# Attention B's stack at four rows per index, copied from two queues, and a new order of SyncE's setup loads

### Which function is being tuned?

```python
xn = layernorm(x)
# A
q, k, v = heads(xn @ Wq + bq), heads(xn @ Wk + bk), heads(xn @ Wv + bv)
A = softmax(causal(q @ k.T / sqrt(8))) @ v @ Wm + bm
# B
h = rmsnorm(xn, w_ln1)
q = h @ Wq;  ckv = h @ Wkva;  latent, k_rope = ckv[..., :16], ckv[..., 16:]
kv = latent @ Wkvb                                # nope keys, and the values
q, k = [q_nope, rope(q_rope)], [kv, rope(k_rope)]
y = xn + softmax(causal(q @ k.T / 8)) @ kv @ Wo
out = x + A + y + shared(rmsnorm(y, w_ln2)) + top2_experts(rmsnorm(y, w_ln2))
```

### What does the change do?

An index of B's stack gets a fourth row, whose weights and table entries are zero; the rows fill 64 partitions less one in each half, and the maximum's row becomes row 63, one of the zero rows. qsB is zeroed once by GpSimd, since the copies leave every fourth row alone. Of the six copies of a stack SyncE issues the three of half 0 and ScalarE the three of half 1: for batch 0 at the end of ScalarE's setup, for the later ones at slot 0 of the round, between two exps. In the setup, SyncE issues A's first copies behind WoN, Wm and sel (semaphore d_wo), and the other ten loads (d_w[3], now 160) behind those copies. The diff, cut to its core:

```diff
-MAX_B = 48
+MAX_B = 63
+ROWS_B = 4
...
-        kcs = tables[0:112, 3 * S:5 * S].rearrange("p (x t) -> p x t", x=2)
+        kcs = tables[:, 3 * S:5 * S].rearrange("p (x t) -> p x t", x=2)
...
-        wkk = sb("wkk", [128, 2, 224], F32R)
+        wkk = sb("wkk", [128, 2, 256], F32R)
...
-        kt_ = sb("kt_", [112, 2, S])
+        kt_ = sb("kt_", [128, 2, S])
...
-            e.tensor_tensor(ks2[s][0:112, :], kt_[:, 0], ks1[s][0:112, :].bitcast(F32), ALU.subtract).then_inc(s_ks, 1)
+            e.tensor_tensor(ks2[s][:], kt_[:, 0], ks1[s].bitcast(F32), ALU.subtract).then_inc(s_ks, 1)
...
-        copies_b = [(k, i) for k in range(3) for i in range(2)]
+        sync_b, act_b = ([(k, i) for k in range(3)] for i in range(2))
+        COPIES_B = len(sync_b) + len(act_b)
...
             s = b % 2
             w.wait_ge(s_pb2, b + 1)
-            if b >= 2:
+            if b < 2:
+                w.wait_ge(s_qz, b + 1)
+            else:
                 w.wait_ge(s_ex, unit(1, b - 2, 5) + 1)
             for k, i in copies:
-                e.dma_start(qsB[s][64 * i + k:64 * i + MAX_B:3].bitcast(F32), pB[:, k, i].bitcast(F32)).then_inc(done, 16)
+                e.dma_start(qsB[s][64 * i + k:64 * i + 64:ROWS_B].bitcast(F32), pB[:, k, i].bitcast(F32)).then_inc(done, 16)
...
-                    t = e.transpose(bk[:, MAX_B * i:MAX_B * i + MAX_B], kt_[0:MAX_B, 0, 128 * i:128 * i + 128], ident[0:MAX_B, 0:MAX_B])
+                    t = e.transpose(bk[:, 64 * i:64 * i + 64], kt_[0:64, 0, 128 * i:128 * i + 128], ident[0:64, 0:64])
...
@@ scalar, end of the setup @@
             prep_nope(0)
             prep_rot(0)
+            stack_b(e, w, 0, act_b, d_br[0])
@@ scalar, in a round, behind exp_unit @@
                     if k == 0 and soon:
                         prep_x(n2)
+                    if k == 0 and body and n1 < NB:
+                        stack_b(e, w, n1, act_b, d_br[n1 % 2])
@@ gpsimd, setup @@
             e.memset(qsA[0][:].bitcast(F32), 0.0).then_inc(s_k1[0], 1)
+            e.memset(qsB[0][:].bitcast(F32), 0.0).then_inc(s_qz, 1)
             stats(0)
...
             e.memset(qsA[1][:].bitcast(F32), 0.0).then_inc(s_k1[1], 1)
+            e.memset(qsB[1][:].bitcast(F32), 0.0).then_inc(s_qz, 1)
@@ sync @@
-            for dst, src in ((raw3, I["WoN"]), (wmA[:], I["Wm"]), (crow[:], I["bm"].broadcast_to([128, 128])), (selw, I["sel"]),
+            for dst, src in ((raw3, I["WoN"]), (wmA[:], I["Wm"]), (selw, I["sel"])):
+                e.dma_start(dst, src).then_inc(d_wo, 16)
+            stack_a(e, w, 0, sync_a, d_ar[0])
+            for dst, src in ((crow[:], I["bm"].broadcast_to([128, 128])),
                              (cbs[0][:].rearrange("p (e i) -> p e i", e=8), I["Wg"].rearrange("e c i -> c e i")), (th[1][:, 0:64], I["sWg"][0]),
...
                 e.dma_start(dst, src).then_inc(d_w[3], 16)
-            stack_a(e, w, 0, sync_a, d_ar[0])
-            stack_b(e, w, 0, copies_b, d_br[0])
+            stack_b(e, w, 0, sync_b, d_br[0])
...
-                        stack_b(e, w, n2, copies_b, d_br[n2 % 2])
+                        stack_b(e, w, n2, sync_b, d_br[n2 % 2])
```

More of the change, by code:

```diff
@@ L149, in build @@
         d_br = [sem(f"d_br{i}") for i in range(2)]
-        d_a0 = sem("d_a0")
+        d_a0, d_wo = sem("d_a0"), sem("d_wo")
         d_c = [sem(f"d_c{i}") for i in range(2)]
@@ L184, in build @@
         s_half, s_ksi, s_wa, s_wb, s_sa = (sem(n) for n in ("s_half", "s_ksi", "s_wa", "s_wb", "s_sa"))
-        s_bv, s_end = sem("s_bv"), sem("s_end")
+        s_bv, s_qz, s_end = sem("s_bv"), sem("s_qz"), sem("s_end")
         s_v, s_g = sem("s_v"), sem("s_g")
@@ L197, in build @@
         stage = pB[:].rearrange("p k a t -> p (k a t)").bitcast(F32)
-        sx, skk = stage[:, 0:512], stage[:, 512:736]
+        sx, skk = stage[:, 0:512], stage[:, 512:768]
         w1, w2 = cols[:, 2:3], cols[:, 3:4]
@@ L318, in stack_b @@
             w.wait_ge(s_pb2, b + 1)
-            if b >= 2:
+            if b < 2:
+                w.wait_ge(s_qz, b + 1)
+            else:
                 w.wait_ge(s_ex, unit(1, b - 2, 5) + 1)
             for k, i in copies:
-                e.dma_start(qsB[s][64 * i + k:64 * i + MAX_B:3].bitcast(F32), pB[:, k, i].bitcast(F32)).then_inc(done, 16)
+                e.dma_start(qsB[s][64 * i + k:64 * i + 64:ROWS_B].bitcast(F32), pB[:, k, i].bitcast(F32)).then_inc(done, 16)
         def wait_b(w, b):
-            w.wait_ge(d_br[b % 2], 16 * len(copies_b) * (b // 2 + 1))
+            w.wait_ge(d_br[b % 2], 16 * COPIES_B * (b // 2 + 1))
         def expert(i):
@@ L528, in prep_kk @@
                 w.wait_ge(s_wa, WKK)
-                mm3(bk[0:112, 0:256], [wkk[:, u, 0:112] for u in range(2)], h1T, True, True)
-                mm3(bk[0:112, 256:512], [wkk[:, u, 112:224] for u in range(2)], h1T, False, True).then_inc(f, 1)
+                mm3(bk[:, 0:256], [wkk[:, u, 0:128] for u in range(2)], h1T, True, True)
+                mm3(bk[:, 256:512], [wkk[:, u, 128:256] for u in range(2)], h1T, False, True).then_inc(f, 1)
             def prep_k2(b):
@@ L670, in setup_wvo @@
                 bk, f = claim(w, now, 1, "wv")
-                w.wait_ge(d_w[3], 208)
+                w.wait_ge(d_wo, 48)
                 for g in range(4):
@@ L955, in prep_kk @@
                     w.wait_ge(s_ks, b)
-                e.tensor_tensor(kt_[:, 0:2], bk[0:112, :].rearrange("p (a t) -> p a t", a=2), kcs, ALU.mult).then_inc(f, 1)
+                e.tensor_tensor(kt_[:, 0:2], bk[:].rearrange("p (a t) -> p a t", a=2), kcs, ALU.mult).then_inc(f, 1)
             def max_unit(br, b, u):
@@ L1036, in moe_route1 @@
                 bk, f = arrived(w, "gate", p)
-                w.wait_ge(d_w[3], 208)
+                w.wait_ge(d_w[3], 160)
                 e.tensor_tensor(L, bk[:, 0:32].rearrange("p (i x) -> p i x", i=4), bc(gb[:], 4), ALU.add).then_inc(f, 1)
@@ L1375, in prep_k2 @@
                     w.wait_ge(s_pv, 4 * (b - 2))
-                e.activation(vB[b % 3][:, :, 0:16], bk[:, 0:2 * MAX_B].rearrange("p (a r k) -> p a r k", a=2, k=3)[:, :, :, 0], ACT.Copy).then_inc(f, 1)
+                e.activation(vB[b % 3][:, :, 0:16], bk[:, 0:128].rearrange("p (a r k) -> p a r k", a=2, k=ROWS_B)[:, :, :, 0], ACT.Copy).then_inc(f, 1)
             def setup_wvo():
@@ L1729, in _ @@
             e.dma_start(first[:], I["first"]).then_inc(d_w[0], 16)
-            e.dma_start(stage[:, 0:736], I["Wxk"]).then_inc(d_w[1], 16)
+            e.dma_start(stage[:, 0:768], I["Wxk"]).then_inc(d_w[1], 16)
             e.dma_start(folds, I["folds"]).then_inc(d_w[1], 16)
@@ L1791, in layout, with by_fours @@
     lat, k0, k1 = kv[:, 0:16], kv[:, 16::2], kv[:, 17::2]
[L1792 to L1799, removed]
+    def by_fours(*parts):
+        return np.stack([*parts, np.zeros_like(lat)], axis=2).reshape(128, 64)
+    plain, turned = by_fours(lat, k0, k1), by_fours(lat, k1, k0)
+    a["Wkk"] = np.concatenate([plain, plain, turned, turned], axis=1)
     a["Wgate"] = f[B + "Wgate"]
@@ L1809, in layout @@
     one, zero = np.ones((16, 256), np.float32), np.zeros((16, 256), np.float32)
-    by_rows = [np.stack(p, axis=1).reshape(48, 256) for p in ((one, cos, cos), (zero, -sin, sin))]
-    a["kcs"] = np.stack([np.concatenate([p, zero, p]) for p in by_rows], axis=1)
+    by_rows = [np.stack(p, axis=1).reshape(64, 256) for p in ((one, cos, cos, zero), (zero, -sin, sin, zero))]
+    a["kcs"] = np.stack([np.concatenate([p, p]) for p in by_rows], axis=1)
     a["ident"] = np.eye(128, dtype=np.float32)
@@ L1825, in layout @@
     side_by_side("folds", ("WnT", 128), ("WkvbT", 128), ("mask", 128), ("Wv", 128))
-    side_by_side("tables", ("cs", 128), ("kcs", 112))
+    side_by_side("tables", ("cs", 128), ("kcs", 128))
     return {n: np.ascontiguousarray(v) for n, v in a.items()}
```

### What did one profiled run look like?

How to read it: one execution, slowest core, us unless ns; L and a number is a source line. 1 busy time by engine, 2 the same in 40 slices (tenths; PEclk the granted TensorE clock), 3 DMA queues, 4 the chain that set the end, 5 groups by cost and what they waited for, 6 DMA issues and landing times.

```text
span 225.0 us, 5186 instructions; the slowest of 8 cores (220.0 to 225.0 us)
## 1 busy us (share of the span) xinstructions
PE 185.1 (82%) x2168; PEld 135.8 (60%) x2168; DVE 146.7 (65%) x310; ACT 94.9 (42%) x150; POOL 68.8 (31%) x89
## 2 busy tenths in 40 slices
PE   0548189957895999897999897899999999947993
PEld 0447177734584766685776666676677665536783
DVE  5689497895885686784874774777764123134992
ACT  2221014102564145556346455463577855223350
POOL 2378006569061089027045202100002403040010
PEclk9999555895898899999999999999999999985799
DMA  5984694300793200890320493000000000001001
GB/s 110 294 214 117 149 150 81 101 3 3 137 146 78 72 4 3 153 138 4 84 61 4 96 151 44 0 6 0 3 0 9 3 0 4 0 0 50 0 0 47
DMA packets 18439, 14.16 MB, mean 63 GB/s; under 512 B 6112, under 2 KB 14752, under 8 KB 18416
## 3 DMA queue, kind: packets, MB, share of 16 engines
q1 hardware_dynamic: 18288, 13.57, 31.4%
q0 software_dynamic: 128, 0.26, 0.4%
HBM read 3.67 MB, written 0.52 MB: 19 GB/s over the span
## 4 chain that ended last, share of the span: by engine, by line
PE 53%; DVE 12%; SPq 11%; issue 8%; DMA 5%; POOL 5%; ACT 4%; POOLq 1%; DVEq 0%; ACTq 0%
PE ps L372 14%; PE psm L372 14%; PE pse L372 12%; PE psv L372 8%; SPq L1739 7%; DVE R L966 5%; DMA qsB<-pB 4%; PE ps L469 2%; ACT PT L1397 2%; SPq L306 2%; SPq L322 1%; POOL tc_ L261 1%; POOL pB L266 1%; DMA ksA<-pA 1%; POOL xn L1611 1%
## 5 line engine op out<-in xcount | busy, mean ns | idle before, releaser
L966 DVE TRANSPOSE_TENSOR_REDUCE R<-psm 128x32 f32<-128x1024 f32 x42 | 52.3, 1246 | 27.1 <-PE psm L372 26.8
L1397 ACT ACTIVATE PT<-pse 128x1024 f32<-128x1024 f32 x42 | 43.0, 1023 | 27.5 <-PE pse L372 27.5
L372 PE MATMUL psm<-qsB,ks 48*128 48x512 f32 (+1 forms) x144 | 23.4, 431 | 1.3 <-DVE R L966 1.3
L372 PE MATMUL pse<-qsB,ks 49*128 49x512 f32 (+1 forms) x144 | 24.1, 441 | 0.0
L372 PE MATMUL pse<-identb,maskb 64*128 64x256 bf16 x128 | 13.4, 290 | 7.4 <-ACT PT L1397 5.0
L1408 ACT ACTIVATE OT<-psv 128x512 f32<-128x512 f32 x16 | 9.6, 599 | 18.0 <-PE psv L372 18.0
L372 PE MATMUL ps<-xs,wqx 128*128 128x256 f32 x72 | 14.2, 351 | 2.8 <-DVE wqx L1134 2.8
L372 PEld LDWEIGHTS psm<-qsB,ks 48*128 48x128 f32 (+1 forms) x144 | 12.6, 192 | 4.0 <-DVE R L966 1.7
L372 PE MATMUL psm<-identb,maskb 64*128 64x256 bf16 x128 | 13.2, 287 | 2.1 <-DVE R L966 1.8
L372 PEld LDWEIGHTS ps<-xs,wqx 128*128 128x128 f32 x72 | 12.0, 246 | 4.7 <-DVE xs L909 3.0
L1621 POOL TENSOR_TENSOR zz<-zz,yy 128x256 f32<-128x256 f32 x4 | 2.9, 726 | 37.4 <-DVE zz L1011 37.4
(11 more groups left out here) (254 smaller groups left out, 378.4 us busy)
## 6 DMA issues: line engine op xcount, KB each, us to landing
qsB<-pB SPq DMA_DIRECT2D x24, 256.0 KB, 6.7
qsA<-pA SPq DMA_DIRECT2D x22, 64.0 KB, 2.1
ksA<-pA SPq DMA_DIRECT2D x22, 64.0 KB, 2.0
tables<-in_tables SPq DMA_DIRECT2D x1, 640.0 KB, 9.4
hT<-in_folds SPq DMA_DIRECT2D x1, 576.0 KB, 7.6
xs<-in_x SPq DMA_DIRECT2D x2, 256.0 KB, 6.9
pB<-in_Wxk SPq DMA_DIRECT2D x1, 368.0 KB, 6.2
PT<-in_WoN SPq DMA_DIRECT2D x1, 256.0 KB, 8.7
```

The source lines that it names most:

```text
L372: return e.matmul(o, l, r, start=start, stop=stop, skip_group_check=True)
L966: e.tensor_reduce(red, max_bank(b, u)[:].rearrange("p i (c q) -> p (i c) q", q=32), AX.X, ALU.max, apply_transpose=True).then_inc(s_mr, 1)
L1397: e.activation(PT[g % 4], exp_bank(b, u)[:], ACT.Exp, scale=(8.0 ** -0.5, 0.125)[br]).then_inc(s_pt, 1)
```

### What were the times without the change?

| | us |
|---|---|
| median of 3 runs | 226.97 (226.85 to 238.48) |
| the profiled execution, its time | 226.76 |
| its span, the slowest core (of 220.0 to 225.0) | 225.0 |
| TensorE matmul busy | 185.1 (82%) |
| VectorE busy | 146.7 (65%) |
| ScalarE busy | 94.9 (42%) |
| GpSimd busy | 68.8 (31%) |
| DMA queue q1, share of 16 engines | 31.4% |

### What was predicted before the run?

The prediction took the kernel to be bound twice, in the setup and at the start of round 0, by SyncE's queue and its copies. Sum: 226.97 - 2.35 - 3.19 + 1.5 = 222.9 us, range 219.5 to 226.3.

### Faster or slower?

The kernel now needs 2.7% less time.

| | before | after |
|---|---|---|
| median | 226.91 us (4 runs) | 220.60 us (4 runs, 220.50 to 222.44) |
| ratio, 95% interval | | 0.9732 (0.9677 to 0.9787) |
| the profiled execution, its time | 226.76 | 220.62 |
| its span, the slowest core | 225.0 | 218.8 (cores 216.9 to 218.8) |

The account below looks back on a forecast made before the run.

Parts of the forecast that it names:

- The wait of 3.19 us that ScalarE had for the copies in round 0: Round 0, before ScalarE overwrites pB: two queues and half the issues each land copies earlier, removing its 3.19 us idle.
- The new order of the setup: Setup: A's copies, behind only three short loads, land near 19 us, not 25.99; VectorE's 2.35 us idle goes.
- ScalarE's issues: Rounds 0, 1 and 2, before the second exp: three added issues put ScalarE 1.9 us behind, costing 0.5 a round, 1.5 in all.
- Zeroing: Setup, GpSimd: zeroing qsB costs four times 0.95 us, ending near 5.7, just inside the 4.09 us GpSimd waited.

### Why the prediction came out as it did

**The main cause.** The gain comes from the spread of the 16 rows that one copy writes, every fourth instead of every third. With that alone (four rows per index, one queue, the old order of the loads) the kernel took 219.18 us against 226.86, ratio 0.9627 (0.9570 to 0.9684); the whole change took 220.60. With all of the new layout but every third row again it took 226.58 us (0.9944), and with 16 rows side by side 241.69 us (1.0630). The rate while copies were under way was 262 to 288 GB/s, about 150 and about 118. The rate does not follow the distance of the rows in proportion: from neighbouring rows to every third it gains a quarter (118 to 150), from every third to every fourth three quarters or more (150 to 262 and 288). Why it does so is not shown by these runs. From the first issue to the last landing a stack took 12.6 us before and some 7.5 with every fourth row, more than a third less. The prediction's sum rested on something else, the queues and the order of the loads.

**The wait of 3.19 us that ScalarE had for the copies in round 0: gone, but the reason given was wrong.** The prediction put its end down to two queues and half the issues on each. With the second queue alone the copies ran as slowly as before and the kernel took 226.38 us (0.9964, 0.9927 to 1.0001). With the rows alone and one queue, the wait was gone on the slowest core and at most 1.64 us on the others. It was also worth more than its 3.19 us: TensorE stood 2.29 us behind it, and its granted clock was then as low as 0.50 for some 2 us, so the lead grew by 4.1 us where the wait went.

**The new order of the setup: right on the core where it was read, and no gain shown from it.** VectorE's idle 2.35 us before its first maximum went as forecast (its start moved from 26.64 to 23.83, 0.3 us of it because x landed earlier). But alone the new order gave a median of 226.97 us, that of the kernel before, and a ratio of 0.9909 (0.9851 to 0.9967) from its three fastest executions: ScalarE then waited 3.04 us for B's first stack. On top of the new rows it gave nothing that can be told (0.9590 against 0.9627, intervals overlapping). The forecast read one core, the slowest: on the seven others VectorE waited only 0.25 to 1.64 us at that place. On cores 0 and 1 of the kernel before, the chain of waits did not pass through A's copies at all, but through 9.3 and 9.1 us of B's first stack. With order and rows together ScalarE of the slowest core overwrote pB in round 0 at 65.83, with the rows alone at 65.19; the kernel with both was 0.9 us ahead at the round's first exp and lost it at a granted clock of 0.50 from 56 to 62 us.

**ScalarE's issues: mis-sized.** The term was 0.5 us in each of three rounds. Measured from the leads of the two traces it was 3.7 us in round 0 (3.4 ahead before it, 0.3 behind three exps later), 0.5 in round 1 and none in round 2. Of the 3.7 us, 2.0 stand before the second exp, which began 4.42 us behind the first and not 2.38. ScalarE waited 0.35 us there for GpSimd to finish the copies' source (54.3), and the three issues then took 2.39 us (the prediction had 1.9). TensorE stood 3.02 us behind it. The other 1.6 us went between the second and the fourth exp (6.56 us against 4.94), at a granted clock of 0.51 from 56 to 60 us where the kernel before had 1.00 from 58 on. From 58 to 60 us that clock was 0.50 to 0.52 on all eight cores; with all six copies on SyncE and the rest of the change kept it was 0.96 to 1.00 on seven. Without the second queue the kernel took 218.65 us, ratio 0.9590 against the change's 220.60 us and 0.9732, so the queue costs the change 0.9 to 1.5%.

**Zeroing: right.** GpSimd zeroed the first qsB in 3.5 us, done by 5.3 us, and no engine waited for it.

**The terms that were missing.** The sum had 2.35 + 3.19 - 1.5 = 4.0 us of gain; 6.3 were measured. TensorE had two stops of 1.5 and 1.3 us in rounds 1 and 2 of the kernel before, in the middle of groups of matmuls and released by nothing ("issue"); one or both stood on six of the eight cores. None is left where the copies write every fourth row (three kernels, all cores). With 16 rows side by side they grew to between 2.0 and 4.5 us. They cost 1.6 and 1.2 us by the leads of the two traces, 2.8 in all. The granted clock behind a stand of TensorE was missing too, on both sides of the sum. By the leads of the slowest cores the gain is made up so: 3.4 us up to the first exp of round 0 (forecast 2.35), 4.1 where the wait for the copies went (3.19), 2.8 from the stops (nothing), less 4.2 for ScalarE's issues (1.5), together 6.1. So that the predicted 222.9 us lay 2.3 us from the time was in part luck: each of its terms was too small, the issues were too cheap by 2.7 us, the stops' 2.8 us were missing, and the largest gain had the wrong cause.

**What stays open.** That the slow copies cause the stops is shown by the target rows alone (none with every fourth row, 1.0 to 1.6 us with every third in the same layout, 2.0 to 4.5 us with neighbours); how is not. The stops stand ahead of the same two matmuls on every core and in every kernel that has them. Round 1's stop in the kernel before (from 102.4 us) begins shortly after instruction packets move: from 100 to 101 us one packet of queue q8 took 11.0% of sixteen engines' microsecond, 1.8 us, and beside TensorE's place of that round in the kernel after 5.8%, 0.9 us. Round 2's stop (from 138.0 us) has such a packet too, 10.7% from 136 to 137 us, against 8.1% in the kernel after. But with two queues and the old rows a packet of 10.6% moved from 95 to 96 us, well ahead of TensorE's place at 100.35, and round 1 had no stop, so a slow packet is not enough by itself, and may do no harm if it moves early. The lines of the queues (packets, MB, share of 16 engines), of the kernel before, 100 to 101 us:

```profile
q8 instruction: 1, 0.02, 11.0%
```

And of the kernel after, 99 to 100 us:

```profile
q8 instruction: 1, 0.02, 5.8%
```

That would fit a load of TensorE's program that comes late behind the copies, but it is a guess: no run here shows whose instructions the packet brought.

### What carries over to other kernels?

Before changing who issues slow SBUF copies, look at which partitions one copy writes: here every fourth row instead of every third brought 262 to 288 GB/s instead of 150 and was worth the rows of zeros, which cost the matmuls nothing (a median of 397 and 398 ns against 397 and 399). When DMA engines are busy but the rate is low (a share of 1.09 to 1.11 at 149 to 157 GB/s here), suspect the target rows, and look for stops of an engine with nothing to wait for (1.3 to 1.6 us here). Issuing copies from an engine of the main chain can cost more than the issues: here three issues of 2.39 us made TensorE stand for 3.02 us, and its granted clock was 0.51 afterwards. Read the chain of more than the slowest core before crediting a shift in the setup.

### What did the runs show of the hardware?

- Six copies of 256 KB within SBUF, each from 128 rows into 16: near 118 GB/s into neighbouring rows, 150 into every third, 262 to 288 into every fourth, all from one queue. From two queues at once: 303 into every fourth row, 148 to 177 into every third. These are rates over 2 or 4 us in the midst of the copies.
- TensorE stopped for 1.3 to 1.6 us in the kernel before, and for 2.0 to 4.5 us with the slowest copies, in the middle of matmuls with nothing to wait for, at the end of a stretch in which slow copies kept the DMA engines full (in the kernel before a share of 1.03 to 1.10 from 98 to 101 us, and the stop from 102.4).
- Matmuls on 48 or 49 rows took 431 ns (psm, the first pass) and 441 (pse, the final scores) on average in the kernel before, on 63 or 64 rows 423 and 428 ns in the kernel after. The medians are 397 and 399 against 397 and 398 ns: they differ by 1 ns at most, and the mean granted clock was 0.917 before and 0.938 after.
- After TensorE had stood for 3.02 us (54.8 to 57.8) in the kernel after, the granted clock was 0.51 of full speed from 56 to 60 us and 0.64 from 60 to 64; after 2.29 us (68.4 to 70.7) in the kernel before it was 0.50 from 72 to 74. It was 1.00 ahead of both.
- Three issues of copies on ScalarE's queue took 1.89 to 2.41 us in rounds 0 to 2, and no engine's busy time counts them.
